# t placed in two halves, and a rebuilt opening of the first token group

**Profile.** The page is one execution under the profiler, slowest core; times in us unless marked ns, Lnnn a source line. Parts: engine busy times, 40 slices in busy tenths (PEclk is TensorE's granted clock), DMA queues, the critical chain, the costliest instruction groups (busy, mean ns, idle before and its releaser), DMA issues.

```text
span 1788.7 us, 28456 instructions
## 1 busy us (share of the span) xinstructions
PE 1758.2 (98%) x8360; PEld 1473.9 (82%) x8360; DVE 1503.0 (84%) x2952; ACT 646.4 (36%) x807; POOL 155.6 (9%) x292
## 2 busy tenths in 40 slices
PE   6899999999999999999999999999999999999999
PEld 5788888888888888888888888888888888888887
DVE  5788988988899888987998988987999898896554
ACT  4433334224433334224433343224433343222321
POOL 4000000110000000010000001011000001000000
PEclk9899999999999999999999999999999999999999
DMA  7655544554655544554555545455554445445553
GB/s 212 194 172 179 163 137 130 178 173 130 188 178 171 158 149 145 166 165 145 186 172 174 162 128 171 154 164 147 160 154 144 143 131 176 152 144 192 188 188 101
DMA packets 161520, 288.87 MB, mean 161 GB/s; under 512 B 17938, under 2 KB 99490, under 8 KB 161074
## 3 DMA queue, kind: packets, MB, share of 16 engines
q1 hardware_dynamic: 149010, 256.96, 44.9%
q0 software_dynamic: 12448, 31.33, 7.4%
HBM read 266.91 MB, written 44.11 MB: 174 GB/s over the span
## 4 chain that ended last, share of the span: by engine, by line
PE 89%; DVE 5%; DMA 3%; issue 1%; ACT 1%; SPq 1%; DVEq 0%; ACTq 0%; POOLq 0%
PE gate_ps L1098 8%; PE gate_ps L1099 8%; PE gate_ps L1100 8%; PE up_ps L1098 8%; PE up_ps L1100 8%; PE up_ps L1099 8%; PE t_wide L1098 6%; PE t_wide L1100 6%; PE t_wide L1099 6%; PE out_ps L1098 6%; PE out_ps L1100 6%; PE out_ps L1099 6%; PE t_wide L1212 2%; PE gate_ps L1128 2%; PE up_ps L1128 2%; DMA w_raw<-w_in 1%
## 5 line engine op out<-in xcount | busy, mean ns | idle before, releaser
L558 ACT ACTIVATE w_hi<-w_raw 128x1024 fp32r<-128x1024 f32 x320 | 341.9, 1068 | 839.5 <-PE up_ps L1100 240.6
L751 DVE TENSOR_TENSOR w_lo<-w_raw,w_hi 128x1024 fp32r<-128x1024 f32 x300 | 366.7, 1222 | 133.5 <-ACT w_hi L558 129.9
L864 DVE COPY_PREDICATED room<-q_mask,code_ps 128x256 f32<-128x256 uint8 (+1 forms) x840 | 362.0, 479 | 2.9
L1098 PE MATMUL gate_ps<-x_both,w_hi 128*128 128x512 f32 (+1 forms) x712 | 283.4, 398 | 8.8 <-DVE x_both L758 8.8
L1100 PE MATMUL gate_ps<-x_both,w_lo 128*128 128x512 f32 (+1 forms) x712 | 279.6, 393 | 0.0
L1099 PE MATMUL gate_ps<-x_both,w_hi 128*128 128x512 f32 (+1 forms) x712 | 279.5, 392 | 0.0
L858 DVE TENSOR_SCALAR q_mask<-room,thr 128x256 uint8<-128x256 f32 (+1 forms) x840 | 272.8, 365 | 0.7
L1098 PE MATMUL up_ps<-x_both,w_hi 128*128 128x512 f32 x672 | 262.3, 390 | 0.4 <-DVE w_lo L751 0.4
L1100 PE MATMUL up_ps<-x_both,w_lo 128*128 128x512 f32 x672 | 261.8, 390 | 0.0
L1099 PE MATMUL up_ps<-x_both,w_hi 128*128 128x512 f32 x672 | 261.8, 390 | 0.0
L1098 PEld LDWEIGHTS gate_ps<-x_both,w_hi 128*128 128x128 f32 x712 | 135.4, 190 | 35.5 <-DVE x_both L758 9.4
(11 more groups left out here) (159 smaller groups left out, 2453.2 us busy)
## 6 DMA issues: line engine op xcount, KB each, us to landing
w_raw<-w_in SPq DMA_DIRECT2D x268, 512.0 KB, 3.8
b_raw<-bgu_gathered SPq DMA_DIRECT2D x261, 128.0 KB, 2.6
w_raw<-weff_scratch SPq DMA_DIRECT2D x32, 512.0 KB, 4.2
bgu_gathered<-bgu_in SPq DMA_DIRECT2D x32, 352.0 KB
x_scratch<-x POOLq DMA_DIRECT2D x32, 256.0 KB, 4.0
out<-x SPq DMA_DIRECT2D x31, 256.0 KB, 2.0
ad_gathered<-ad_in SPq DMA_DIRECT2D x32, 192.0 KB
w_raw<-ad_gathered SPq DMA_DIRECT2D x12, 512.0 KB, 3.5
```

Of the source, the lines that this page charges most:

```text
L558: return nc.scalar.activation(dst, src, ACT.Copy)
L751: done = nc.vector.tensor_tensor(by_tile(w_lo, c % SLOTS), raw_by_tile(c, last), f32(by_tile(w_hi, c % SLOTS)), ALU.subtract)
L864: add(lambda: nc.vector.copy_predicated(target, q_mask[:, 2 * (i % 3) + chain, 0:width], code_of.to_broadcast([P, width])), after=0, befor ...
L1098: mm(out_ap, w_hi_ap, m_hi, start=start, stop=False)
```

**Timings so far.**

- median of three runs: 1788.95 us (1788.12 to 1789.63)
- the profiled execution: 1790.32 us
- its span: 1788.7 us
- TensorE matmul busy: 1758.2 us (98%)
- VectorE busy: 1503.0 us (84%)
- ScalarE busy: 646.4 us (36%)
- transfers: 288.87 MB, mean 161 GB/s

**Task.**

```python
t    = einsum('bri,bni->bnr', A[idx], x)
gate = x @ W_gate.T + einsum('bor,bnr->bno', B_gate[idx], t_gate) * 0.5
up   = x @ W_up.T   + einsum('bor,bnr->bno', B_up[idx],   t_up)   * 0.5
act  = silu(gate) * up
x    = x + act @ W_down.T + (adapter of act) * 0.5
w    = nearest code of ((weight + lora_B @ lora_A * 0.5) / scale) * scale + lora_B @ lora_A * 0.5
x    = x + x @ w.T
```

**Modification.** In the first group, gate 0 and up 0 are computed together, two tiles of x at a time, and up 0 is loaded behind the first part of x. Gate 1's weights are loaded to `gated` (the products' buffer, here `w_first`) instead of `w_raw`, ahead of the second A unit. The second tile of B is read from `bgu_in` directly into x's buffer (`b_second`); it no longer waits for the gathers, which are spread between the loads of units 6 and 7. In every group `place_gu` works in two halves of 256 tokens, each after its own A unit, and its mask is also applied by ScalarE from `t_rest`. `round_b` comes ahead of the silu, `split_b` ahead of the product. The codebook's small steps and the reciprocal of the scale move behind `place_gu` on VectorE. What opens a group becomes a function (`opening`), called at the end of the group before. Cut to its core (the SyncE loop of the later units is shifted by two units, and the semaphore counts are renumbered):

```diff
+        w_first = gated[:, :, :].rearrange("p a n -> p (a n)")
+        b_second = x_raw[0:6 * RANK, :, :].rearrange("p a (b n) -> p (a b) n", n=2 * P)
...
@@ -277,7 +297,8 @@
             load_unit(U_G0, None, w_in[0, :, :])
             for part, loaded in zip(FIRST_PARTS, x_first_loaded):
                 sp.dma_start(x_staged[:, part, :], x_in[0, :, part, :]).then_inc(loaded, 16)
-            load_unit(U_UP0, None, w_in[1, :, :])
+                if part.start == 0:
+                    load_unit(U_UP0, None, w_in[1, :, :])
             wait(idx_ready, 1)
             first = [adapter(0, b) for b in range(BG)]
             def load_a_first(s):
@@ -289,19 +310,36 @@
                                  agu_in[first[s * (BG // 2) + b], :, :, :].rearrange("a p m n -> (a p) m n")).then_inc(w_loaded[c % 2], 16)
 
             load_a_first(0)
-            for b in range(BG):
-                rows = slice(b % 2 * RANK, b % 2 * RANK + RANK)
-                sp.dma_start(b_raw[rows, b // 2, :],
-                             bgu_in[first[b], 0, :, :].rearrange("a r n -> (a r) n")).then_inc(b_first_loaded, 16)
+            sp.dma_start(w_first, w_in[4 - U_P, :, :]).then_inc(w_first_loaded, 16)
             load_a_first(1)
-            load_unit(4, 0, w_in[4 - U_P, :, :])
+
+            def load_b_rows(raw, n, part, loaded):
+                for b in part:
+                    rows = slice(b % 2 * RANK, b % 2 * RANK + RANK)
+                    sp.dma_start(raw[rows, b // 2, :],
+                                 bgu_in[first[b], n, :, :].rearrange("a r n -> (a r) n")).then_inc(loaded, 16)
+
+            def copy_b(raw, copied):
+                for c in range(1, 3):
+                    sp.dma_start(raw[32 * c:32 * c + 32, :, :], raw[0:32, :, :]).then_inc(copied, 16)
+
+            load_b_rows(b_raw, 0, range(BG), b_first_loaded)
+            wait(x_split, FIRST_PARTS[0].stop)
+            load_b_rows(b_second, 1, range(BG // 2), b_second_loaded)
             wait(b_first_loaded, 16 * BG)
-            for c in range(1, 3):
-                sp.dma_start(b_raw[32 * c:32 * c + 32, :, :], b_raw[0:32, :, :]).then_inc(b_loaded, 16)
-            for b in range(BG):
-                if b == BG // 2:
-                    load_unit(5, 0, w_in[5 - U_P, :, :])
-                gather_b(0, b // 4, b % 4, first[b])
+            copy_b(b_raw, b_loaded)
+            load_unit(5, 0, w_in[5 - U_P, :, :])
+            load_b_rows(b_second, 1, range(BG // 2, BG), b_second_loaded)
+            for b in range(BG // 4):
+                gather_b(0, b // 4, b % 4, first[b], b_first_gathered)
+            wait(b_second_loaded, 16 * BG)
+            copy_b(b_second, b_second_copied)
+            for b in range(BG // 4, BG):
+                if b == 4:
+                    load_unit(6, 0, w_in[6 - U_P, :, :])
+                if b == 6:
+                    load_unit(7, 0, w_in[7 - U_P, :, :])
+                gather_b(0, b // 4, b % 4, first[b], b_first_gathered)
...
-                copy(t_rounded[0:NARROW, :], t_masked[0:NARROW, :]).then_inc(t_rounded_s, 1)
-                act.wait_ge(t_rounded_s, 2 * g + 1)
+            def place_gu(g, s):
+
+
+                copy(by_pair(t_lower_rows, s), wide(NARROW, s)[:, :, 0, :]).then_inc(t_lower, 1)
+                act.wait_ge(t_summed, 8 * g + 3 * s + 3)
+                for m in range(2):
+                    nc.scalar.activation(by_token(t_rounded, s, m), by_token(t_rest, s, m), ACT.Copy,
+                                         scale=mask_gu[0:NARROW, BG // 2 + m:BG // 2 + m + 1]).then_inc(t_rounded_s, 1)
+                act.wait_ge(t_rounded_s, 5 * g + 2 * s + 2)
                 for c in range(2):
                     for m in range(2):
-                        last = copy(t_gu[32 * c:32 * c + 32, m, :, :],
-                                    f32(t_rounded[32 * m:32 * m + 32, :]).rearrange("r (s n) -> r s n", s=NPAIR))
+                        last = copy(t_gu[32 * c:32 * c + 32, m, 2 * s:2 * s + 2, :],
+                                    f32(by_pair(t_rounded[32 * m:32 * m + 32, :], s)))
                 last.then_inc(t_hi_placed, 1)
 
-            def place_t(n, rows_in, sets, dst):
...
+                rounded.then_inc(w_rounded, 1)
             round_ab(0, PIECES[0][1], q_b_first)
+
+            def opening(g, first=False):
+                base, half = g * U_FFN, g * (U_FFN // 2)
+
+                def done(v):
+                    act.wait_ge(unit_done, base + (v + 1))
+
+                done(U_G0)
+                if first:
+                    act.wait_ge(w_first_loaded, 16)
+                    copy(w_hi[:, 0, :], w_first).then_inc(w_rounded, 1)
+                    act.wait_ge(w_split, 5)
+                else:
+                    round_unit(4, half)
+                if not first:
+                    round_b(g * LN_B, 2 * P)
+                for s in range(2):
+                    done(U_A + s)
+                    place_gu(g, s)
+                if first:
+                    act.wait_ge(b_loaded, 32)
+                    copy(b_stack[:, :, :], b_raw[:, :, :]).then_inc(b_rounded, 1)
+                round_unit(5, half)
+                round_unit(6, half)
+                act.wait_ge(lora_done, g * FT + 1)
+                if first:
+                    act.wait_ge(b_second_copied, 32)
+                    copy(b_stack[:, :, :], b_second).then_inc(b_rounded, 1)
+                else:
+                    round_b(g * LN_B + 1, 2 * P)
+                silu_pair(g * FT, 0)
+                round_act(g * FT, 0, act_hi[:, 0:1, :])
+                round_unit(7, half)
...
                             paired(q)
+                            round_b(g * LN_B + q + 1, 2 * P)
                             silu_pair(g * FT + q, 1 + k // 2)
-                            round_b(g * LN_B + q + 1, 2 * P)
                             round_act(g * FT + q, 1 + k // 2, act_hi[:, bass.ds(q, 1), :])
                         if k == 4:
...
             for j in range(KT):
                 split_x(j, j, slice(j, j + 1), staged=True)
-                if j == KT // 2 - 1:
-                    dve.wait_ge(code_loaded, 16)
-                    codebook(range(0, 6))
-            split_unit(U_UP0, U_UP0)
-            codebook(range(6, 9))
-            split_unit(U_A, U_A)
-            codebook(range(9, len(chain)))
-            split_unit(U_A + 1, U_A + 1)
-            dve.wait_ge(unit_done, U_G0 + 1)
-            split_unit(4, 4)
-            split_ab(0, PIECES[0][1], q_b_first)
-            split_b(0, 2 * P)
-
-            dve.wait_ge(exp_step, EXP_STEPS)
-            nc.vector.reciprocal(e_recip, e_scale).then_inc(scale_ready, 1)
+                if j + 1 == FIRST_PARTS[0].stop:
+                    split_unit(U_UP0, U_UP0)
+            for s in range(2):
+                split_unit(U_A + s, U_A + s)
 
             def piece_steps(n, width):
 
...
+            def place_gu(g, s):
+
+
+                cols = slice(s * HALF_TG, (s + 1) * HALF_TG)
+                t, parts = by_pair(t_masked[0:NARROW, :], s), wide(0, s)
+                nc.vector.tensor_copy(t, parts[:, :, 1, :]).then_inc(t_summed, 1)
+                dve.wait_ge(t_summed, 8 * g + 3 * s + 1)
+                nc.vector.tensor_tensor(t, t, parts[:, :, 0, :], ALU.add).then_inc(t_summed, 1)
+                dve.wait_ge(t_summed, 8 * g + 3 * s + 2)
+                dve.wait_ge(t_lower, 2 * g + s + 1)
+                nc.vector.tensor_tensor(t_rest[:, cols], t_masked[0:NARROW, cols], t_lower_rows[:, cols],
+                                        ALU.add).then_inc(t_summed, 1)
+                dve.wait_ge(t_summed, 8 * g + 3 * s + 3)
+                nc.vector.tensor_tensor(by_mask(t_masked, s), by_mask(t_rest, s), pair_mask(), ALU.mult).then_inc(t_masked_s, 1)
+                dve.wait_ge(t_masked_s, 3 * g + s + 1)
+                dve.wait_ge(t_rounded_s, 5 * g + 2 * s + 2)
+                nc.vector.tensor_tensor(t_masked[0:NARROW, cols], t_masked[0:NARROW, cols], f32(t_rounded[0:NARROW, cols]),
                                         ALU.subtract).then_inc(t_rest_s, 1)
-                dve.wait_ge(t_rest_s, n + 1)
-                for m in range(sets):
-                    for p in range(2):
-                        rows = slice(32 * (2 * m + p), 32 * (2 * m + p) + 32)
-                        source = t_masked[rows, :].rearrange("r (s p n) -> r s p n", s=2, p=2)[:, :, p, :]
-                        last = nc.vector.tensor_copy(dst(m, p), source)
+                dve.wait_ge(t_rest_s, 3 * g + s + 1)
+                for m in range(2):
+                    last = nc.vector.tensor_copy(t_gu[LO, m, 2 * s:2 * s + 2, :], by_pair(t_masked[32 * m:32 * m + 32, :], s))
                 last.then_inc(t_lo_placed, 1)
 
-            LO = slice(4 * RANK, 6 * RANK)
-            t_rest = gated[:, 0, :]
...
+            def opening(g, first=False):
+                base = g * U_FFN
+
+                def done(v):
+                    dve.wait_ge(unit_done, base + (v + 1))
+
```

(196 more changed lines are left out.)

23 lines of the change are left out of this document (3 added, 20 removed).

**Effect.**

| | before | after |
|---|---|---|
| median of four runs | 1789.09 us | 1804.27 us |
| profiled execution (span) | 1790.32 us (1788.7) | 1806.22 us (1804.6) |
| TensorE idle (span less busy) | 30.5 us | 39.4 us |

The account below looks back on a forecast made before the run. TensorE was taken to bound the kernel everywhere but in the first 60 us. The opening's 11 us, 2.5 us for t and 1 us for B made 14.5 us, less 3.5 us gave 11 us: 1778 us, range 1771 to 1785.

Parts of the forecast that it names:

- The opening, 11 us: First 60 us: TensorE's waits for the second A unit, t and B's second tile, with slow clock; 11 us won.
- the wait of 5.95 us: Opening, TensorE waiting for B's second tile through the gathers: 5.95 us gone, plus about 3 us of slow stretch after it.
- the wait ahead of pair 0's adapter products: Opening, TensorE's 4.47 us wait for the placed t: most of it kept, 1 us counted as won.
- 1 us was counted for the second A unit: Opening, TensorE's 2.34 us wait for the second A unit: it comes at most a little sooner, 1 us won.
- Later groups, 3.5 us: Groups after the first: 2.5 us won for t by hidden halves, perhaps 1 us for B.
- The 2.5 us waited for t: Later groups, TensorE's waits for t: the halves of the placing hide, 2.5 us won.
- The strongest way to the other side: Third B tile behind all eight gathers: TensorE waits there for what it saved, codebook steps hold up VectorE; about 1790 us.
- the term for B in the later groups: Later groups, TensorE's 3.2 us of waits for B: perhaps 1 us won by B's earlier rounding.
- the deduction of 3.5 us for transfers and VectorE: Taken off the 14.5 us sum: transfers already run at 205 to 211 GB/s, VectorE must start quantizing pieces sooner; 3.5 us.

**Why the prediction was wrong.**

The forecast was 1778 us, 11 us faster; measured were 1804.27 us against 1789.09. It was right on the opening and wrong on what follows it.

- **The opening, 11 us: held.** B's second tile loaded directly takes away the wait of 5.95 us and the low clock behind it: pair 1's adapter products start 9.7 us sooner, and pair 20 11.2 us sooner. Its terms came out near what was counted: the wait ahead of pair 0's adapter products fell from 4.47 to 2.30 us, 2.2 us where 1 us was counted, and what is left is for B's first tile, as was foreseen; gate 1 starts at 29.05 instead of 30.80 us where 1 us was counted for the second A unit. That the sum fits to 0.2 us is in part luck: in four variants of the changed kernel with the same work in the opening, pair 20 started 7.1 to 11.8 us sooner.
- **Later groups, 3.5 us: missed, but small.** The 2.5 us waited for t went, and 2.7 us for up 1's weights came.
- **The strongest way to the other side: not that one.** The feared wait behind the gathers, for B's third tile, was one of 1.36 us; what the codebook's steps did to it was not measured by itself.
- **The step that failed** is the term for B in the later groups, with the deduction of 3.5 us for transfers and VectorE. The earlier rounding of B was counted as a gain of 1 us; that VectorE's part of it, taking B's rest, moves ahead of the product in the loop of pairs was put at nothing, and VectorE was charged only for quantizing pieces that start sooner. That move cost about 12 us. With VectorE's B rest ahead of the product, nothing covers the time in which ScalarE rounds the product: VectorE idles up to 0.93 us in a pair, cannot build up its lead, and TensorE waits at the end of each gate and up phase. With VectorE's order alone put back the changed kernel took 1792.48 us instead of 1804.27; with ScalarE's order alone put back it took 1803.27 us; with the new order on both engines in the old kernel, and nothing else, 1805.25 us against 1790.09.
- **What the forecast did not have at all** is SyncE's pause. The added transfers moved 31 instructions ahead of the loop, and a pause of about 3 us, at a fixed place of SyncE's program, came to stand just ahead of the last adapter load of the phase. With both engines' order put back the kernel took 1792.31 us; with nine idle instructions besides, which move the pause into a wait of SyncE, it took 1781.14 us, 9.4 us faster than the 1790.53 us of before. Sixteen such instructions in the old kernel, which bring the pause to that load, made it 1802.60 us.

So the slowdown has two causes of like size, shown by taking away first the one and then the other: by the ratios to before, VectorE's order is worth 0.70% (1.0083 to 1.0013, about 12.5 us), the pause of SyncE another 0.70% (1.0013 to 0.9943, about 12.5 us). The pause was not moved with the new order kept, so what it costs there by itself was not measured. Without them the change gives most of what was forecast. Why they cost more than the waits: behind each of the four waits of the changed kernel (2.9 to 5.6 us) TensorE's clock stood at the lower of its two levels for 3.4 to 10.2 us, and the stretch from there to the next group took 2.7 to 3.0 us longer, the one behind the last 1.7 us.

**What to carry to other kernels.**

An operation that stands between a result and the return of its rounding is cover; before it is moved ahead, ask what the engine will do in the hole, above all when that engine is 84% busy and works ahead of the bottleneck. A lead that shrinks shows in no wait until the loop ends: measure how long before its use a tile is ready, pair by pair, and not only the waits of the bottleneck. And when transfers are added to an engine's program, look for pauses without a semaphore, and at what stands behind them.

**What the runs showed of the hardware.**

SyncE pauses for 2.8 to 4.0 us at a place that belongs to its program and not to its work: behind the 463rd instruction in all eight kernels (a pass of the inner loop counted once), in each of the first three groups. Nine or sixteen instructions put ahead did not move it in the program; they brought other work to it. In each pause the trace has a transfer on the instruction queue; within the pause of the kernel after (272.81 to 275.60 us), by queue:

```profile
q1 hardware_dynamic: 116, 0.28, 32.9%
q14 instruction: 1, 0.01, 0.8%
```

So it looks like the fetch of the next piece of code, which begins only when SyncE, coming out of its inner loop, gets there; that the fetch is what it waits for was not tested by itself. The Trainium skill, "Runtime: NRT & Kernel Launch", section "Instruction fetch mechanics", says that each engine's instructions are refilled in blocks through a queue of their own, and that crossing into the next block is mostly hidden. That the place is fixed in the program agrees with such a boundary; the cost does not: here the pause was in plain sight, 2.79 us in the kernel after and 3.82 us in the kernel before, and it mattered only where a load stood behind it. A second pause, of 3.4 to 4.3 us, stands in all eight kernels where SyncE's loop over the groups branches back; in the phase behind it TensorE had no wait over 1.3 us up to the phase's end.
